# Cross attention over windows and a 4-bit FFN on one core: steps written out, VectorE's work reordered, the FFN's bias and last sum on GpSimd, two x1 buffers

**Profile.** One profiled execution on the slowest core, in us unless ns is written; L12 is line 12 of the kernel. 1 busy time (PEld: TensorE's weight loads), 2 busy tenths in 40 slices (PEclk: granted clock), 3 DMA queues, 4 the chain that ended last, 5 costly groups with the idle time before them and its releaser, 6 DMA issues.

```text
span 344.4 us, 9820 instructions
## 1 busy us (share of the span) xinstructions
PE 278.2 (81%) x3809; PEld 191.0 (55%) x3809; DVE 298.4 (87%) x500; ACT 253.1 (73%) x492; POOL 165.3 (48%) x122
## 2 busy tenths in 40 slices
PE   6945865789879997789398897789778979777984
PEld 2322434655657566556276566556655568565942
DVE  5689996997999799997959889997999799999565
ACT  4632687699597959897669959898799869564852
POOL 8621682666366615572446715572358534423210
PEclk9975799899998999999989999999999998899899
DMA  4895117613642275226632265126720454000103
GB/s 135 174 117 96 61 34 118 96 63 50 166 36 93 63 115 94 43 92 81 147 25 93 66 118 89 39 93 70 163 16 32 83 107 31 32 31 2 63 3 122
DMA packets 148553, 27.14 MB, mean 79 GB/s; under 512 B 135572, under 2 KB 139800, under 8 KB 148508
## 3 DMA queue, kind: packets, MB, share of 16 engines
q1 hardware_dynamic: 147644, 25.98, 38.9%
q10 hardware_dynamic: 864, 0.53, 0.9%
HBM read 13.91 MB, written 4.19 MB: 53 GB/s over the span
## 4 chain that ended last, share of the span: by engine, by line
DVE 37%; PE 25%; ACT 13%; issue 13%; SPq 5%; POOL 3%; DMA 3%; DVEq 0%; ACTq 0%; POOLq 0%
DVE v_diag L825 10%; DVE row_max L831 5%; PE ps_s L1110 4%; PE ps_m L1171 4%; PE ps_o L1153 4%; SPq L390 4%; DVE row_sum L837 4%; ACT att L658 4%; DVE stats L773 3%; DVE pt L847 3%; PE ps_m L1090 3%; PE ps_t L1135 3%; PE ps_s L1120 2%; DVE vt L814 2%; DVE x L859 2%
## 5 line engine op out<-in xcount | busy, mean ns | idle before, releaser
L485 POOL TENSOR_TENSOR probs<-probs,inv_sum 128x1024 f32<-128x1024 f32 x32 | 61.7, 1928 | 66.3 <-DVE inv_sum L843 66.3
L1153 PEld LDWEIGHTS ps_o<-pt,v_diag 128*128 128x128 f16 x1488 | 52.1, 100 | 45.5 <-issue 29.6
L825 DVE TENSOR_SCALAR v_diag<-v_parts,batch_of_row 128x2048 f16<-128x2048 f16 x64 | 67.4, 1084 | 7.5 <-PE ps_o L1153 7.5
L1153 PE MATMUL ps_o<-pt,v_diag 128*128 128x64 f16 x1488 | 56.0, 196 | 21.2 <-DVE v_diag L825 10.5
L632 ACT ACTIVATE probs<-ps_s 128x512 f32<-128x512 f32 x64 | 38.1, 596 | 47.1 <-PE ps_s L1120 46.8
L1110 PE MATMUL ps_s<-k_diag,q_diag 128*128 128x64 f16 x1536 | 60.3, 199 | 7.7 <-DMA k_diag<-k_parts 4.3
L1110 PEld LDWEIGHTS ps_s<-k_diag,q_diag 128*128 128x128 f16 x1536 | 58.0, 102 | 12.1 <-issue 8.5
L479 POOL TENSOR_TENSOR v_parts<-vt,v_parts 128x1024 f16<-128x1024 f32 x16 | 37.1, 2316 | 50.1 <-ACT v_parts L624 50.1
L831 DVE TENSOR_REDUCE row_max<-ps_s 128x16 bf16<-128x512 f32 x64 | 42.1, 658 | 9.7 <-PE ps_s L1110 9.6
L847 DVE TENSOR_TENSOR pt<-ps_t,pt 128x512 f16<-128x512 f32 x62 | 42.1, 679 | 7.1 <-ACT pt L647 6.9
L658 ACT ACTIVATE att<-ps_o 32x256 f32<-32x256 f32 x124 | 46.1, 371 | 1.8 <-PE ps_o L1153 0.7
(11 more groups left out here) (130 smaller groups left out, 424.3 us busy)
## 6 DMA issues: line engine op xcount, KB each, us to landing
x_sb<-in_x SPq DMA_DIRECT2D x8, 512.0 KB, 3.5
c_sb<-in_ctx SPq DMA_DIRECT2D x8, 512.0 KB, 4.4
q_diag<-q_parts SPq DMA_DIRECT2D x128, 32.0 KB, 2.5
xr_sb<-in_x SPq DMA_DIRECT2D x8, 512.0 KB, 3.5
k_diag<-k_parts SPq DMA_DIRECT2D x28, 128.0 KB, 2.5
result<-x SPq DMA_DIRECT2D x14, 256.0 KB, 2.0
x<-in_L_ffn_qweight SPq DMA_DIRECT2D x4, 256.0 KB, 4.8
k_diag<-k_parts ACTq DMA_DIRECT2D x4, 128.0 KB, 4.6
```

The costliest lines, as they stand in the source:

```text
L485: pool.tensor_tensor(src, src, inv_sum[:, o % 2, :].unsqueeze(2).broadcast_to([P, CELLS, KB]), ALU.mult).then_inc(normed, 1)
L825: op = dve.tensor_scalar(v_diag[:, :, blocks, :, b, :], src, batch_of_row[:, b:b + 1], None, ALU.mult)
L1153: last = pe.matmul(value_banks(at, q // 2)[:, q % 2, cell:cell + 64], v_diag[:, vp * 2 + half, 4 * q + j, :, :, :] .rearrange("p h b c -> ...
```

**Starting point.**

- median of three runs: 344.99 us
- the profiled execution: 346.24 us, span 344.4 us
- VectorE busy: 298.4 us (87%)
- TensorE busy: 278.2 us (81%)
- ScalarE busy: 253.1 us (73%)
- GpSimd busy: 165.3 us (48%)
- mean granted TensorE clock: 0.943

**Task.**

```python
q = Wq @ layernorm(x) + bq ; k = Wk @ ctx + bk ; v = Wv @ ctx + bv      # per batch, 64 x 64 weights
k_win, v_win = windows of 16 positions of the padded k and v
dots = einsum('bhdt,bhdtw->bhtw', q, k_win) * hd ** -0.5
out  = einsum('bhtw,bhdtw->bhdt', softmax(dots), v_win)
x1   = x + Wo @ out + bo
W    = (nibbles(qweight) - zeros[g_idx]) * scales[g_idx]                # 512 x 512, float16
res  = x1 + (float16(layernorm(x1) @ W) + bias)
```

**Patch.**

1. `run_steps` writes out steps 2 to 6; there is no loop on the device.
2. VectorE takes the moments of x of the next step but one in slot 5, not of the next in slot 1 (step 0 does both); all four `v_diag` copies of part 0 stand in slot 2. GpSimd's `root` for them goes to slot 6.
3. `outputs` of the steps 0 to 5 runs on GpSimd in slot 6 (in the last step in slot 4). Those of the last two steps stay on VectorE.
4. There are two x1 buffers by the step's parity, and `residual` waits for the store of the step two before.
5. SP issues both stores in slot 7, behind the second half of q_diag.

```diff
@@ run_steps
-    with eng.Fori(0, (STEPS - 4) // 2) as i:
-        step(Step(i, 2), True, True, True, True)
-        step(Step(i, 3), True, True, True, True)
-    step(Step(0, STEPS - 2), True, True, True, True)
+    for k in range(2, STEPS - 1):
+        step(Step(0, k), True, True, True, True)
...
-        x1 = sb("x1", [P, PAIRS, T])
+        x1s = [sb(f"x1{i}", [P, PAIRS, T]) for i in range(2)]
...
         def x1_of(at, pr):
-            return (x_sb if is_last(at) else x1)[:, pr, :]
+            return (x_sb if is_last(at) else x1s[at.par])[:, pr, :]
@@ SP, step
-                    if done2 and s in (2, 3):
-                        store(at.shift(-2), s - 2)
...
                     if nxt and s == 7:
                         spread_q(at.shift(1), 1)
+                    if done2 and s == 7:
+                        store(at.shift(-2), 0)
+                        store(at.shift(-2), 1)
@@ GpSimd
+            def outputs(at, pr):
+                if at.k == 0 and pr == 0:
+                    pool.wait_ge(late_in, 16 * N_LATE_LOADS)
+                pool.wait_ge(ff_out, at.after(2, pr))
+                pool.tensor_tensor(ff_of(at, pr), ff_of(at, pr), bias_sb[:, :], ALU.add).then_inc(ff_biased, 1)
+                pool.wait_ge(ff_biased, at.after(2, pr))
+                pool.tensor_tensor(x1_of(at, pr), x1_of(at, pr), ff_of(at, pr), ALU.add).then_inc(out_ready, 1)
@@ GpSimd, step
-                    if nxt and s == 2:
+                    if cur and not done and s == 2:
                         root(at.shift(1), mean_var, x_var, rstd, shift, x_rstd)
+                    if cur and s == 6 and at.k + 2 < STEPS:
+                        root(at.shift(2), mean_var, x_var, rstd, shift, x_rstd)
                     for st, o in lagged_octet(s, NORM_LAG, cur, done, at):
                         normalise(st, o)
+                    if done2 and s == (6 if nxt else 4):
+                        outputs(at.shift(-2), 0)
+                        outputs(at.shift(-2), 1)
@@ VectorE, residual
                 if not is_last(at):
-                    dve.wait_ge(stored[pr], at.before(16))
+                    if at.k > 1:
+                        dve.wait_ge(stored[pr], at.shift(-1).before(16))
@@ VectorE, outputs
+                if at.k == STEPS - 2 and pr == 0:
+                    dve.wait_ge(out_ready, at.before(2))
@@ VectorE, step
-                    if nxt and s == 1:
+                    if cur and not done and s == 1:
                         moments_x(at.shift(1))
+                    if cur and s == 5 and at.k + 2 < STEPS:
+                        moments_x(at.shift(2))
...
-                    if cur and s in (2, 3):
-                        v_diagonals(at, 0, (range(0, 2), range(2, NB))[s - 2])
-                    if done2 and s in (2, 3):
-                        outputs(at.shift(-2), s - 2)
+                    if cur and s == 2:
+                        v_diagonals(at, 0, range(0, NB))
```

More of the change, by code:

```diff
@@ L184, in build @@
         g_i, g_f, gneg_f = carve(IN_F, I32), carve(IN_F, F32), carve(IN_F, F32)
-        words = [(x1, x2)[c // 2][:, c % 2, :].bitcast(I32) for c in range(KC)]
+        words = [(x1s[0], x2)[c // 2][:, c % 2, :].bitcast(I32) for c in range(KC)]
         lev_h, z_h, s_h, hot_h = (x2t[:, n // 2, (n % 2) * 512:(n % 2) * 512 + 512] for n in range(4))
@@ L863, in moments_x1 @@
                 dve.wait_ge(x1_ready, at.after(2, pr))
-                statistics(pr, x1, stats2, x1_stats)
+                statistics(pr, x1s[at.par], stats2, x1_stats)
                 if pr == PAIRS - 1:
```

**Effect.** Run time went down by 2.8%.

The changed kernel takes **339.18 us** (median of four runs: 334.11, 337.97, 340.39 and 341.25), the kernel before beside it 345.03 us. By these medians that is 0.983 of before. Runs more than 1.5 per cent above the fastest of a kernel, here the two above 340 us, count as slow and stay out of a ratio: the ratio of the fast ones is 0.9718, with an interval of 0.9646 to 0.979, so faster by 2 to 3.5 per cent. The forecast was 334.5 us in a range of 331.5 to 344.6. The sign is right and the time lies in the range, 4.7 us above the forecast. What needs an explanation beside the 4.7 us is the spread: four runs of one kernel lie 7 us apart. The kernel before lay within 0.2 in the three runs shown ahead, though over all the later runs beside the experiments it went from 342.7 to 347.7, so its runs lay up to 5 us apart too.

The account below looks back on a forecast made before the run. VectorE led, but counted only where waited for, along a 36.84 us step path through VectorE and ScalarE. Loop -4.8, five steps -4.8, step 1 -0.6, last step -0.3 made -10.5: 334.5 us, range 331.5 to 344.6.

Parts of the forecast that it names:

- Path and parts of a step: Path closing a step, in three parts: 17.30, 12.79 and 5.79 us; step 35.88 instead of 36.84, -4.8 over five.
- hold of 0.69 in slot 1: Slot 1: the v_diag pair, now earlier, meets GpSimd's normalisation, so the next row maximum starts 0.69 us later.
- hold of slot 6: Slot 6: one v_diag held by GpSimd's four new sums, 0 to 1.16 us, taken as 0.5.
- part (b): From slot 3's row maximum over TensorE and ScalarE to slot 6's transposed probabilities: 13.47 to 12.8 us.
- The tie of slot 2: Slot 2: VectorE's fourth v_diag and GpSimd's remainder of v ask 0.02 us apart; forecast takes VectorE as first.
- rival 1: Slot 2: GpSimd's remainder of v precedes the fourth v_diag every step, costing 1.9 us; about 344.0 us, chance 0.30.
- rival 2: GpSimd first in slot 2, and slot 6's sums hold v_diag fully; about 347.3 us, slower, chance 0.11.
- The loop: Loop written out: jump back 3.97 and entry 0.85 us saved, -4.8; bound -4.0 if the entry's part belongs elsewhere.
- Step 1: Step 1, no output work yet: -1.74, +1.33 and a little of ScalarE's pauses; -0.6 us.
- The last step: Last step: GpSimd's remainder of v holds one v_diag copy, eating most of what sums and slot 3 return; -0.3 us.
- Stores and waits: Stores moved to slot 7 on SP's queue and the stored-x1 wait: 0, bounded by 1 us either side.
- Rival 3: Only the jumps are won; TensorE's or ScalarE's 31 us close the step: about 340 us, chance 0.05.

Follow-up runs that it names:

- two kernels with the order fixed: Changed kernel with a wait in slot 2: GpSimd's remainder of v behind the four v_diag, 331.18 us; or VectorE's fourth v_diag behind that remainder, 351.26 us.
- first profile: Profile of the changed kernel as first timed, median 339.18 us; the profiled run took 341.25 us.
- second profile: Profile of the same changed kernel, code unaltered, timed again beside other kernels: 334.89 us, ratio 0.9671 to the kernel before.
- VectorE first: Changed kernel plus a wait: GpSimd's remainder of v, part 1, waits until the fourth v_diag of slot 2 is done; 331.18 us, ratio 0.9613.
- kernel with only the order changed: Kernel before with its loop written out and VectorE's new order, outputs still on VectorE: 353.95 us, ratio 1.0223.

**Why the prediction was right, and where not.**

*Path and parts of a step.* Right where nothing is held: 17.28, 12.48 and 5.33 us against 17.30, 12.79 and 5.79. The hold of 0.69 in slot 1 came at 0.68, ScalarE's pause of 0.50 went, and the moments found cover in slot 5, even with one of their small instructions held there (1.04 us at 118.08; in slot 1 it took 0.17). Of the 0.78 us by which such a step is better than forecast, 0.46 are the hold of slot 6 and what lay around it: I had priced it at 0.5, and it was 0.04. In part (b) ScalarE kept a pause of 0.22, and the part is 0.31 shorter than forecast all the same.

*The tie of slot 2.* This is the step that failed, though the time lay in the range. The forecast took "VectorE is first", rival 1 "GpSimd is first, in every step, as both times hang on the same ScalarE instruction". The times do hang together: GpSimd starts 1.96 to 1.98 us behind the start of the group wherever the clock kept. But the margin that decides is about 0.01 us, and so neither is a case for a whole execution: in one profile one group is held, in the other four, of the five steps and the last. Rival 1 had the margin and the price right (0.02 us; 1.9 us, measured 1.90). The two kernels with the order fixed show both ends, 35.1 and 37.3 us a step. The Trainium skill (SBUF — State Buffer, Who interferes with whom) has the port pair locked for a whole instruction by the engine that issues first; the traces agree, 4.64 against 2.73 us for the same four instructions.

*TensorE behind a hold.* Not in the forecast or in rival 1: TensorE stands 2.31 us, and where its clock falls then, the hold costs 2.62 us instead of 1.90. The v_diag of slot 6 was held nearly in full in one step of five (1.51 us); rival 2 wanted that in each.

*The loop*, -4.8: mis-sized. By the runs it is 2.6 us; in the profile 3.62 at the jump, and the entry's 0.85 went with a fall of the clock, which the bound of -4.0 had allowed for. The prediction had set the clock aside as "not the matter", and it was in this term. Why the last stretch gives 0.66 back with the loop written out, and where the remaining microsecond between the spans and the medians is, these runs do not settle.

*Step 1*, -0.6: in the first profile +0.85 (91.18 against 90.33), in the second -0.64 (89.69). In both TensorE stood 2.11 us for the row maximum of slot 3. In the first the clock fell behind that pause, to 0.64 between 72 and 76 us and 0.90 in the stretch, and the gain was gone; in the second it kept at 1.00 there, and the stretch had 0.95, as before the change.

*The last step*, -0.3: it was -1.27 (63.77 against 65.04). The hold came as forecast (GpSimd asks 0.57 us behind the start, 4.60 us for the four), and the stretch is shorter all the same. How much of that is the two sums and the pair of slot 3, and how much the clock (0.97 where it was 0.91), is not shown; in the second profile, also with a hold, the stretch takes 65.37 us at 0.95, no less than before. With VectorE first it takes 62.24 at 1.00. The two of the changed kernel, -1.27 and +0.33, lie inside the bounds given.

*Stores and waits*, 0: right as far as a row tells. The page has 2.7 us of waits for k_diag in the whole span, where the earlier trace rows have 4.3:

```profile
L1125 PE MATMUL ps_s<-k_diag,q_diag 128*128 128x64 f16 x1536 | 61.4, 201 | 5.4 <-DMA k_diag<-k_parts 2.7
```

*The sum.* 334.5 us stands near the middle of what the kernel does, 332 to 341, and that is in part luck, since errors of both signs meet in it. Without a hold it would be 331 (the kernel with VectorE first), 3 us better than forecast: the step is 0.8 shorter than I summed, five times, and the last stretch 2.8 shorter than before where I had 0.3, against which the loop brings 2.2 less. The holds and the clock bring the rest back. The first profile has 2.6 us a held group over the kernel without any, (339.2 - 328.9) / 4; the falls of the clock and the held v_diag of slot 6 are in that.

*Rival 3* (TensorE's or ScalarE's time closes the step) came true as a bound, though at another place: not at the kernel before with 36.84 us, but for ScalarE at 35.0. There 0.7 us taken out of VectorE's slot 6 came off the step in full, and 0.7 us off its slot 1 hardly at all.

**What to carry to other kernels.**

Where two engines take turns on something and a forecast rests on who asks first by a few hundredths of a microsecond, treat it as a draw that can fall anew in each step, not as two cases, and remove it: here one wait on the engine that has time took the hold out of every step, and with it 1.9 us or more for each. Before gathering small instructions on the leading engine, look at what the other engine wants in that gap; two pairs did as well as four in a row, without a tie. And once the leading engine has been relieved, ask for each slot who waits for it: one v_diag taken out of slot 6 brought 0.7 us a step where slot 0 had taken a pair, and lost 0.1 where it had to stand third in slot 1; a pair taken out of slot 1 brought 0.1. And before laying the spread of the runs to one cause, look at a kernel in which that cause is fixed: here one of two still spread by 7 us.

**What the runs showed of the hardware.**

- Which engine went first changed with a start recorded 0.01 us earlier or later; GpSimd at 1.96 us behind the start of four v_diag was served ahead of the fourth (three of three), at 1.97 or 1.98 us it waited (four of four in the change, five of five in the kernel with only the order changed).
- Very small instructions are held too: VectorE's 128x2 operation of 0.17 us took 1.03 or 1.04 us in most steps beside GpSimd's remainder of k, 1.16 us.
- TensorE's granted clock fell for a short while behind some pauses and not behind others of the same length: scores of 1.49 and 0.86 us behind 2.31 us each, and both again in slot 0 behind the same 1.05 and 0.81. What tells them apart is open. In slot 0 such a fall costs 0.5 us; before a tie it may save more than that.
- A jump back in a loop over the engines' programs cost its step 3.6 us in the profile; written out, the whole took 2.6 us less by the medians.
